# Keys and queries of all heads projected ahead of the masks, scores issued ahead of later maxima, and a head's six expert parts summed on GpSimd

**Profiler page.** The page is one execution under the profiler, slowest core; times in us unless marked ns, Lnnn a source line. Parts: engine busy times, 40 slices in busy tenths (PEclk is TensorE's granted clock), DMA queues, the critical chain, the costliest instruction groups (busy, mean ns, idle before and its releaser), DMA issues.

```text
span 302.7 us, 6154 instructions; the slowest of 8 cores (298.3 to 302.7 us)
## 1 busy us (share of the span) xinstructions
PE 260.6 (86%) x2302; PEld 203.5 (67%) x2302; DVE 195.6 (65%) x534; ACT 101.1 (33%) x235; POOL 63.9 (21%) x96
## 2 busy tenths in 40 slices
PE   6598396789949899999999778978798989999995
PEld 2484384789727466788956234856577659999994
DVE  2899989644583977067785264365438628876776
ACT  1345141332225567952314123413324212111210
POOL 2759900220181000011102236021223010000000
PEclk9689779998986999999989577577759999888989
DMA  6899000000000036000000004822346200770000
GB/s 194 234 268 328 14 0 1 2 0 2 1 1 2 1 112 225 3 2 2 1 1 0 2 0 159 311 86 77 153 158 208 111 0 16 240 253 17 0 2 17
DMA packets 6717, 24.28 MB, mean 80 GB/s; under 512 B 1184, under 2 KB 1440, under 8 KB 6176
## 3 DMA queue, kind: packets, MB, share of 16 engines
q1 hardware_dynamic: 6400, 22.40, 22.5%
q10 hardware_dynamic: 288, 1.49, 1.7%
HBM read 23.70 MB, written 0.13 MB: 79 GB/s over the span
## 4 chain that ended last, share of the span: by engine, by line
PE 59%; DVE 25%; issue 6%; POOL 4%; ACT 2%; DMA 2%; SPq 0%; POOLq 0%; DVEq 0%; ACTq 0%
PE psum L777 53%; DVE area L1519 4%; DVE area L1469 3%; DVE area L1663 2%; DVE area L1347 2%; PE psum L909 2%; PE psum L793 1%; DMA X<-in_x_dram 1%; POOL small_work L1840 1%; DVE H L1803 1%; DMA w_fexp<-area 1%; POOL area L1956 1%; PE psum L1021 1%; DVE area L1475 1%; DVE area L1449 1%
## 5 line engine op out<-in xcount | busy, mean ns | idle before, releaser
L777 PE MATMUL psum<-area 128*64 128x65 f32 (+7 forms) x1248 | 103.4, 283 | 4.4 <-DVE area L1388 1.4
L777 PEld LDWEIGHTS psum<-area 128*64 128x64 f32 (+5 forms) x1248 | 85.6, 156 | 22.3 <-issue 7.9
L1840 POOL TENSOR_TENSOR small_work<-small_work,pw 128x1 f32<-128x1 f32 (+1 forms) x16 | 9.2, 578 | 114.6 <-DVE small_work L1274 80.7
L777 PE MATMUL psum<-identb 128*128 128x512 bf16 x70 | 21.9, 459 | 3.5 <-POOL identb L2022 2.0
L1519 DVE TENSOR_REDUCE area<-psum 128x2 f32<-128x512 f32 x32 | 19.8, 674 | 6.7 <-PE psum L777 6.7
L753 ACT ACTIVATE area<-psum 128x128 f32<-128x128 f32 x34 | 9.4, 277 | 38.3 <-PE psum L777 37.2
L709 ACT ACTIVATE area<-psum 128x512 f32<-128x512 f32 x24 | 12.6, 598 | 25.6 <-PE psum L777 25.6
L616 ACT ACTIVATE area<-psum 128x512 f32<-128x512 f32 x32 | 17.3, 600 | 4.6 <-PE psum L777 4.5
L1663 DVE TENSOR_REDUCE area<-psum 128x2 f32<-128x512 f32 x24 | 15.0, 679 | 5.7 <-PE psum L777 5.7
L909 PE MATMUL psum<-identb,area 128*96 128x128 bf16 x128 | 11.9, 255 | 6.7 <-DVE area L1469 6.5
L777 PEld LDWEIGHTS psum<-identb 128*128 128x128 bf16 x70 | 7.7, 112 | 14.4 <-issue 5.8
(11 more groups left out here) (281 smaller groups left out, 426.7 us busy)
## 6 DMA issues: line engine op xcount, KB each, us to landing
area<-in_experts_dram SPq DMA_DIRECT2D x31, 384.0 KB, 4.6
w_mamba<-in_mamba_dram SPq DMA_DIRECT2D x1, 2816.0 KB, 13.7
w_mamba<-in_mom_dram SPq DMA_DIRECT2D x1, 2440.0 KB, 10.9
w_fexp<-in_fexp_dram SPq DMA_DIRECT2D x1, 2056.0 KB, 21.1
w_w_in<-in_w_in_dram ACTq DMA_DIRECT2D x1, 1288.0 KB, 8.2
w_w_in<-in_experts_dram SPq DMA_DIRECT2D x3, 384.0 KB, 4.8
w_ctx<-in_ctx_dram SPq DMA_DIRECT2D x1, 512.0 KB, 3.6
w_rot<-in_rot_dram SPq DMA_DIRECT2D x1, 512.0 KB, 15.7
```

Of the source, the lines that this page charges most:

```text
L777: return nc.tensor.matmul(out, lhsT, rhs, start=first, stop=last)
L1840: nc.gpsimd.tensor_tensor(out, base, pw[:, 0:out.shape[-1]], ALU.pow).then_inc(*K.step("pool", name))
```

**Starting point.**

| what | value |
| --- | --- |
| time, median of 3 runs | 303.7 us (303.05 to 304.08) |
| the profiled execution | 304.43 us, span 302.7 us on core 4 (cores 298.3 to 302.7) |
| busy over the span | PE 260.6 us, DVE 195.6, ACT 101.1, POOL 63.9 |
| chain that ended last | PE 59%, DVE 25%, issue 6%, POOL 4%, ACT 2%, DMA 2% |
| 150 to 160 us | PE busy 9.65 of 10, DVE 7.21, granted clock 0.92 |
| 160 to 170 us | PE busy 7.99, DVE 5.69, granted clock 0.88 |
| 170 to 180 us | PE busy 7.83, DVE 4.35, granted clock 0.67 |
| 180 to 190 us | PE busy 8.87, DVE 4.38, granted clock 0.67 |
| 190 to 230 us, in tens | PE busy 9.92, 8.06, 7.10, 9.22; granted clock 0.59, 0.66, 0.77, 0.72 |
| 230 to 240 us | PE busy 9.87, granted clock 1.00 |

**Reference program.**

```python
x = x + L0_attn(layernorm(x))      # a state-space mixer and a gated MLP
x = x + L0_xattn(layernorm(x))     # attention to a context, 32 heads
x = x + L0_ffn(layernorm(x))       # 8 low-rank experts
x = x + L1_attn(layernorm(x))      # the block below
x = x + L1_xattn(layernorm(x))
x = x + L1_ffn(layernorm(x))       # 32 routed experts and a shared one

# L1_attn: H, D, R, S, K, EV = (8, 32, 6, 2, 2, 2); b=4, t=256, DV=64
q = (hidden_states @ Wq).reshape(b, t, H, D).transpose(2, 0, 1, 3)
k = (hidden_states @ Wk).reshape(b, t, H, D).transpose(2, 0, 1, 3)
v = (hidden_states @ Wv).reshape(b, t, H, DV)
scores = softmax(einsum('hbtd,dn->hbtn', q, Wgate))
w, idx = top_k(scores, K);  w = w / sum(w)
full = one_hot weights at idx + S; full[..., :S] = 1 / S; full = full / sum(full)
rw = full.transpose(3, 1, 2, 0);  mask = (rw != 0)
qe = einsum('hbtd,hde->hbte', q, Wq_exp) ...   # one query, one key per expert
ke = einsum('hbtd,hde->hbte', k, Wk_exp) ...
qe, ke, ve = qe * mask, ke * mask, v * mask
attn = softmax(einsum('rbqhd,rbkhd->rbhqk', qe, ke) / D ** 0.5)
o = einsum('rbhqk,rbkhd->rbqhd', attn, ve)
o = einsum('rbthd,rbth->bthd', o, rw)          # the sum over a head's experts
o = o * silu(hidden_states @ Wg)
return o.reshape(b, t, 512) @ Wo
```

**Change tried.**

- The dummy matmuls: 14 become 1 ahead of turning the second 128 normalised rows, 10 become 2 ahead of the first maxima, 1 becomes 4 ahead of the first scores; those ahead of turning the masks go with that turn.
- The mask is read from the selection itself, before the weights are normalised (that follows later, in `routed`). It is copied over the 32 columns of each expert in bf16 (`kept`) and turned by four matmuls with the identity, where before it was transposed, copied and multiplied with the constant `spread`.
- The keys stay unmasked in SBUF (`KR`, by ScalarE), and VectorE multiplies them with the masks in PSUM; before, ScalarE copied the masks and VectorE multiplied the keys in PSUM. For head 0 VectorE makes the bf16 keys as well.
- Keys are projected two and four heads at a time and queries four at a time, alternating between heads that lie on different 32 rows; all are done by the end of head 0's turn.
- In a head's turn the scores of head n come ahead of the maxima of head n + 2.
- GpSimd sums the six experts of heads 0 to 6 in three additions, where VectorE had one reduction; choosing the core's own rows of x is moved behind head 1's values.

```diff
-WARM = dict(start=12, fT=5, fr=3, aT=14, amT=1, aem=1, as0=10, at0=1, aoF=4, tT=4,
+WARM = dict(start=12, fT=5, fr=3, aT=1, aem=1, as0=2, at0=4, aoF=4, tT=4,
             tout=3, eT=9, gate_up=3)
...
+        kept = [sb(f"kept{k}", [P, NT, AR, AD], BF16) for k in range(HSLOTS)]
         below = sb("below", [P, 4, 4])
         lower = sb("lower", [P, MG, MG])
-        spread = sb("spread", [P, AH * 2, RH * AD], BF16)
...
-        b.MK = view(0, 3296, [P, NT, AH, AR])
-        b.MKT = view(0, 3392, [P, T], BF16)
...
         late = packs["fexp"]
-        b.QE = [shaped(late[0:SHIFT, 256 * k:256 * (k + 1)], (ARP, P)) for k in range(HSLOTS)]
-        b.KE = [shaped(late[0:SHIFT, 1024 + 512 * k:1024 + 512 * (k + 1)], (ARP, T)) for k in range(HSLOTS)]
-        b.NM = [shaped(late[0:SHIFT, 3072 + 128 * k:3072 + 128 * (k + 1)].bitcast(BF16), (ARP, P))
-                for k in range(HSLOTS)]
-        b.QEB = [view(0, 7872 + 128 * k, [SHIFT, ARP, P], BF16) for k in range(2)]
+        b.QE = [shaped(late[0:SHIFT, 256 * k:256 * (k + 1)], (ARP, P)) for k in range(AH)]
+        b.KE = [shaped(late[0:SHIFT, 2048 + 512 * k:2048 + 512 * (k + 1)], (ARP, T)) for k in range(HSLOTS)]
+        b.KR = [view(0, 4032 + 512 * k, [SHIFT, ARP, T]) for k in range(AH)]
+        b.NM = [view(0, 8128 + 128 * k, [SHIFT, ARP, P], BF16) for k in range(HSLOTS)]
         b.KEB = [view(0, 8640 + 256 * k, [SHIFT, ARP, T], BF16) for k in range(2)]
+        b.QEB = [view(0, 10192 + 128 * k, [SHIFT, ARP, P], BF16) for k in range(AH)]
+        b.QEP = [shaped(late[0:SHIFT, 512 * k:512 * (k + 1)], (2 * ARP, P)) for k in range(AH // 2)]
+        b.QEBP = [view(0, 10192 + 256 * k, [SHIFT, 2 * ARP, P], BF16) for k in range(AH // 2)]
...
+        def kept_of(h):
+
+            return b.MK[:, :, h, :].unsqueeze(3).broadcast_to([P, NT, AR, AD])
...
+            def queries_low(p):
+                act.wait_ge(*K.ready("tensor", ("aeq", p)))
+                nc.scalar.copy(b.QEBP[p].rearrange("p e t -> p (e t)"), K.bank(("aeq", p))[0:SHIFT, :]).then_inc(
+                    *K.step("scalar", ("qe_low", p), frees=("aeq", p)))
+
+            def queries(p):
+                act.wait_ge(*K.ready("tensor", ("aeq", p)))
+                nc.scalar.copy(b.QEP[p].rearrange("p e t -> p (e t)"), K.bank(("aeq", p))[0:SHIFT, :]).then_inc(
+                    *K.step("scalar", ("qe", p), frees=("aeq", p)))
+
+            def raw_keys(h):
+                act.wait_ge(*K.ready("tensor", ("aek", h)))
+                nc.scalar.copy(b.KR[h].rearrange("p e t -> p (e t)"), K.bank(("aek", h))[0:SHIFT, :]).then_inc(
+                    *K.step("scalar", ("raw", h), frees=("aek", h)))
...
-                mom_masks(0)
-                mom_masks(1)
-                mom_queries(2)
-                mom_masks(2)
-                mom_masks(3)
+                queries(0)
+                queries_low(1)
+                queries(1)
                 act.wait_ge(*K.ready("tensor", "ag"))
                 nc.scalar.activation(b.AG[:, :], K.bank("ag"), ACT.Tanh, scale=0.5).then_inc(*K.step("scalar", "thag"))
+                raw_keys(2)
+                raw_keys(3)
+                for p in range(2, AH // 2):
+                    queries_low(p)
+                    queries(p)
                 for n in range(AH):
-                    if n + 3 < AH:
-                        mom_queries(n + 3)
                     for g in range(RH):
                         mom_weights(n, g)
-                    if n + 4 < AH:
-                        mom_masks(n + 4)
+                    if n == 0:
+                        for h in range(HSLOTS, AH):
+                            raw_keys(h)
                 gated_out("aoF_first", 0, A_FIRST)
...
+                    mom_queries(0)
+                    mom_raw_keys(0, 2)
+                yield
+                ps = take(("av", i))
+                mm(ps, b.AT[:, 0, own_of(i)], w_av[:, 0, :], True, False)
+                if i == NT - 1:
+                    mom_masks(0)
+                mm(ps, b.AT[:, 1, own_of(i)], w_av[:, 1, :], False, True).then_inc(*K.step("tensor", ("av", i)))
+
+            def mom_queries(h):
+
+                m = RH * AD
+                banks = [take(("aeq", h // 2 + n), VALUE_BANKS) for n in range(2)]
+                pe.wait_ge(*K.ready("vector", "own_queries"))
+                for n in range(2):
+                    if n:
+                        pe.wait_ge(*K.ready("tensor", ("aeq_first", h)))
                     for e in range(ARP):
-                        last = mm(ps[0:m, e * width:(e + 1) * width], w_t[r, kk, e * m:(e + 1) * m], src[r, kk, :])
-                    last.then_inc(*K.step("tensor", (n, h)))
+                        for z in range(2):
+                            r, at = part_of((h + 2 * z + n) % 4), (ARP * n + e) * P
+                            last = mm(banks[z][0:m, at:at + P], w_aeq[r, h // 4, e * m:(e + 1) * m], b.AQO[r, h // 4, :])
+                            if e == ARP - 1:
+                                last.then_inc(*K.step("tensor", ("aeq", h // 2 + z) if n else None))
+                    if n == 0:
+                        K.name_last("tensor", ("aeq_first", h))
+
+            def mom_raw_keys(h, n):
+
+                m = RH * AD
+                banks = [take(("aek", h + z)) for z in range(n)]
+                pe.wait_ge(*K.ready("scalar", ("ak", NT - 1)))
+                for e in range(ARP):
+                    for z in range(n):
+                        r = part_of((h + z) % 4)
+                        last = mm(banks[z][0:m, e * T:(e + 1) * T], w_aek[r, h // 4, e * m:(e + 1) * m], b.AK[r, h // 4, :])
+                        if e == ARP - 1:
+                            last.then_inc(*K.step("tensor", ("aek", h + z)))
 
             def mom_masks(h):
 
-                m = RH * AD
                 ps = take(("aem", h))
                 if h == 0:
                     stay_warm(ps, "aem")
-                pe.wait_ge(*K.ready("scalar", ("mask_rows", NT - 1)))
+                pe.wait_ge(*K.ready("pool" if h else "vector", ("kept", h)))
                 for e in range(ARP):
-                    last = mm(ps[0:m, e * T:(e + 1) * T], spread[:, 2 * h + e, :], b.MKT[:, :])
+                    for i in range(NT):
+                        last = mm(ps[0:RH * AD, e * T + i * P:e * T + (i + 1) * P],
+                                  kept[h % HSLOTS][:, i, RH * e:RH * (e + 1), :].rearrange("p r d -> p (r d)"),
+                                  identb[:, :])
                 last.then_inc(*K.step("tensor", ("aem", h)))
...
             def mom_heads():
 
-                mom_masks(0)
+                mom_max(0)
                 mom_masks(1)
-                mom_max(0)
-                mom_operands(2)
+                ps = take("ag")
+                pe.wait_ge(*K.ready("pool", "own_turned"))
+                times_rows(ps, b.ATO, w_ag).then_inc(*K.step("tensor", "ag"))
+                mom_turn_max(0)
+                mom_raw_keys(2, 2)
+                mom_masks(2)
+                mom_queries(HSLOTS)
                 mom_max(1)
-                mom_turn_max(0)
-                mom_masks(2)
-                mom_masks(3)
-
-                pe.wait_ge(*K.ready("pool", "own_turned"))
-                times_rows(take("ag"), b.ATO, w_ag).then_inc(*K.step("tensor", "ag"))
-                mom_turn_max(1)
                 for n in range(AH):
+                    mom_scores(n)
+                    if n == 0:
+                        mom_turn_max(1)
+                        mom_masks(3)
+                        mom_raw_keys(HSLOTS, HSLOTS)
                     if n + 2 < AH:
                         mom_max(n + 2)
-                    if n + 3 < AH:
-                        mom_operands(n + 3)
-                    mom_scores(n)
+                    if n + HSLOTS < AH:
+                        mom_masks(n + HSLOTS)
                     if n >= 1:
                         mom_weigh(n - 1)
                     if n + 2 < AH:
                         mom_turn_max(n + 2)
-                    if n + 4 < AH:
-                        mom_masks(n + 4)
                 turn_rows("aoF_first", b.AO[:, 0:A_FIRST * P], K.ready("vector", "a_gated_first"))
                 mom_weigh(AH - 1)
...
                 chain(nc.vector.scalar_tensor_tensor(out=sel, in0=rk, scalar=1.5, in1=pr, op0=ALU.is_lt, op1=ALU.mult))
+                chain(nc.vector.tensor_scalar(b.MK[:, i, :, AS:AR], sel, 0.0, None, ALU.not_equal), ("a_mask", i))
+                if i == NT - 1:
+                    nc.vector.tensor_copy(kept[0][:, :, :, :], kept_of(0)).then_inc(*K.step("vector", ("kept", 0)))
+                if i == 0:
+                    routed(i)
+
+            def routed(i):
+
+                sel = b.r2d[i][2]
+                tot, inv = b.r1[i][1:3]
...
-                nc.vector.tensor_scalar(mk, rw, 0.0, None, ALU.not_equal).then_inc(*K.step("vector", ("a_mask", i)))
```

(144 more changed lines are left out.)

52 lines of the change are left out of this document (14 added, 38 removed).

**After the run.** The edit saved 7.0% of the run time.

The changed kernel takes 282.9 us (281.0 to 284.66, 4 runs) where the kernel before takes 303.73 us (303.05 to 304.08): a ratio of 0.9296, 95% interval 0.9218 to 0.9374, or 21 us less. One of the four runs (284.66 us) was a slow one, in which four of the cores lagged at a lower clock, and the ratio is taken without it. The profiled execution took 284.38 us with a span of 282.6 us on core 4.

What follows compares the result with a forecast made beforehand. TensorE was taken to set the pace from 155 to 240 us at a granted clock of 0.6 to 0.8, VectorE's maxima second; 303.7 less 8 ahead of the loop and 7 in it gave 289 us, range 281 to 297.

Steps and rivals of the forecast that it cites:

- dropping dummies gives 2.9 us and about 3 us: Ahead of the loop: cutting 14 dummies to one saves 2.9 us; dropping eight of ten before the first maxima, about 3.
- The strongest contrary case: Without dummies the clock stays near 0.6 through all heads, GpSimd's additions delay the next combine: about 306 us; slower 0.04.
- the mask is ready earlier: Ahead of the loop: mask ready after the selection, some 2.3 us earlier; an added copy costs about half a microsecond.
- issuing scores ahead of later maxima recovers about 3 us: In the loop: scores wait 4.9 us for banks held by maxima; issued earlier they lose about 3 of it.
- the sum on GpSimd is worth about 2 us: In the loop: VectorE loses seven reductions, 5.8 us in all, of which perhaps 2 lay on the path.
- alternating row groups hides 2 us, the doubled mask matmuls cancel it: Key projections, 7.1 us: alternating over row groups may hide 2, about cancelled by the doubled number of mask matmuls.
- GpSimd's later choice of rows of x gives 1 to 2 us: In the loop's sum: GpSimd choosing the rows of x later brings 1 to 2 us more.

**Why the prediction was right in its number and wrong in its reasons.**

The forecast was 289 us, from 281 to 297, as a sum of eight microseconds ahead of the heads' loop and seven in it; measured were 282.9 us against 303.73 us, 21 us less. The direction held, and the time lies in the range, 6 us below the number. Most of the terms did not hold, and the largest source was not among them. "The loop" is the stretch from the first to the last weighed values of the eight heads, and a round of it is one head's turn; "the turned rows" are the second 128 normalised rows, whose transposition opens the stretch ahead of it.

**The main cause.** The keys and queries of all heads are projected before the loop, which falls from 42.9 to 29.6 us (medians of the cores): 13.3 of the 21 us. In the kernel before, a round took banks from the ring of six for three maxima, two projections and then three scores, so that two banks of the scores were those of the maxima, and the scores waited for VectorE to finish reading them, 4.9 us in all on core 4; in that rhythm TensorE's granted clock swung between 0.50 and 0.82 (core 0, 195 to 215 us). After the change no projection stands between maxima and scores, the wait is gone, and the clock is 1.00 on core 0 from 190 us to the end of the loop. Shown by a run: a variant of the new kernel with the old order of maxima and scores took 0.933 of the kernel before, with a loop of 30.0 us. Merely passing over two banks between maxima and scores in four rounds, with no work added, raised that to 0.971 (11.5 us more) and the loop to 42.0 us. Of the 12 us in the loop 5.7 were idle time of TensorE itself; the rest was the same work at a clock of 0.72 instead of 0.92. The new kernel with only the projections put back into its loop was not run, so that the new path of the masks has a share in the shorter loop is not excluded.

**How much of it is the clock.** On core 1 the loop fell from 43.13 us at a mean clock of 0.70 to 29.36 us at 0.93, while TensorE's idle time in it hardly changed (4.06 and 3.51 us). Length times clock is 30.2 before and 27.3 after, so only 2.9 us at full clock were removed; at the old clock these 27.3 would take 39.0 us. By this estimate, which lets idle time grow with a lower clock too, some 4 of the 13.8 us are waits and moved work, and nearly 10 are the clock. A run agrees: the kernel before with five dummy matmuls in each of four waits, its dependencies untouched, took 294.68 us instead of 299.56 (0.9809, 0.9736 to 0.9881) and had a loop of 35.3 us at a clock of 0.93 (core 1). Within the new kernel, cores 3 and 4 need 32.6 and 32.8 us for the loop where the six others need 28.8 to 31.2; core 4's clock fell again to 0.66 between 200 and 210 us, and its mean was 0.83. The Trainium skill, "TensorE: Matmul & The Clock Gate", section "A second HAM failure mode: psum-queue depth-cycling", tells of a kernel in which cycling through PSUM banks lets TensorE idle briefly between groups so often that its clock falls and rises again; the trace of the kernel before agrees, with gaps of 1.4 to 1.8 us ahead of the scores and a clock of 0.50 to 0.84 in stretches of 5 us, both on core 4 between 200 and 225 us. The run of the next paragraph does not fit gaps alone.

**Removing the waits alone was not enough.** With the projections left in the loop of the kernel before but issued behind the scores, the waits shrank to 0.3 to 0.6 us and the time stayed (ratio 0.9989, 0.9948 to 1.003). TensorE's idle time in the loop was 3.3 us, as in the new kernel, yet the loop took 41.8 us at a mean clock of 0.73, and TensorE was busy 4.72 and 5.00 of 5 us in two stretches at 0.50 (core 0). That the projections must leave the rounds does not follow either, as the dummies in the waits brought the clock back with the projections in place. Which property of a round holds the clock down was not isolated.

**Step: dropping dummies gives 2.9 us and about 3 us.** This failed. With the dummies alone cut in the kernel before (14 to 1 ahead of turning the rows, 10 to 2 ahead of the first maxima) the time was 1.0033 of it (0.9991 to 1.0074); with the old numbers put back in the new kernel it was 280.63 us, ratio 0.9318 (0.9249 to 0.9387) against 0.9296. The dummies did stand on the path, and the rows are turned 2.5 to 3 us earlier without them, but the clock then falls to 0.56 to 0.67 (core 0) and the work behind takes the time back. The strongest contrary case named this danger, that the clock stays low with the dummies gone; it came true ahead of the loop and not in it.

**Step: the mask is ready earlier.** The forecast had 2.3 us here, less a copy of half a microsecond. The mask does follow VectorE's selection of the experts at once (at 161.04 us, 0.18 us long), and its copy takes 0.36 us. With the old numbers of dummies put back in the new kernel, it takes 10.9 us from the turned rows to the first maxima instead of 15.6. That is 4.7 us, more than the forecast, at a higher clock (1.00 on core 4 from 165 to 170 us, 0.76 before). What the mask's path alone gave was not measured. The sum of 8 us ahead of the loop is near the measured 9.7 us (the first values are weighed at 184.0 us instead of 193.7), but the dummies gave nothing to it (with their old numbers the first values come at 184.2 us): it comes from this stretch and from a faster one behind the first maxima, where for instance the gate projection of the core's own rows takes 1.94 us instead of 3.75 (core 4).

**Step: issuing scores ahead of later maxima recovers about 3 us.** This gave nothing in the new kernel: with the maxima put back ahead, the time was 282.0 us (0.933, 0.9244 to 0.9416). The forecast read the wait rightly and put its end down to the order; with the projections gone, the wait stays away in either order. What the order alone would do with the projections still in the loop was not run.

**Step: the sum on GpSimd is worth about 2 us.** This failed. With VectorE's reduction back the time was 278.96 us (0.9262, 0.9196 to 0.9327). VectorE has slack in the new loop, busy 24.85 of 29.55 us (core 0) even with the reductions.

**Step: alternating row groups hides 2 us, the doubled mask matmuls cancel it.** The key projections fell from 7.1 us busy for six heads to 3.6 us for eight, more than said, while the mask matmuls went from 4.4 to 3.8 us (core 4). Both groups also ran at another clock, so the shares were not separated.

**Step: GpSimd's later choice of rows of x gives 1 to 2 us.** This was not undone by itself. The trace before does not show it: from 167 to 241 us on core 4 only 0.6 us of TensorE's idle time and none of VectorE's are put down to GpSimd.

That the time fell into the range was in good part luck: of the forecast's 15 us about 11 stood for terms that, undone one at a time, measured nothing (dummies 2.9 and 3, order 3, sum 2), and 13 us came in the loop, by the estimate above most of them from a clock that the sum had left out.

**What to carry to other kernels.**

Where several steps take buffers in turn from one ring, count how many are taken between two steps that follow each other closely: here two projections between maxima and scores made the scores wait for the maxima's reader, though the scores depend on neither. Ask of each gap on TensorE not only how long it is but what clock the rows behind it run at, and price removed dummies at that clock too; here the gap's own microseconds were the smaller part. Check the clock after a wait has been taken away, as in one run it did not come back. A wait can be tested for both by passing over buffers, which adds no work, and by filling it, which removes none of the dependency.

**What the runs showed of the hardware that was not expected.**

- A TensorE busy 5.00 of 5 us can run at a granted clock of 0.50 for a whole stretch (kernel before with the projections behind the scores, core 0, 200 to 205 us), while five 512-column dummies in each of four waits kept it at 1.00 from 200 us to the end of the loop (core 1), with the same work and the dummies besides.
- The same program keeps its clock on some cores and loses it on others: in the new kernel the loop took from 28.8 to 32.8 us across the eight cores of one execution.
- Two loops with the same idle time of TensorE, 3.3 us, ran at mean clocks of 0.92 (new kernel, 29.6 us) and 0.73 (kernel before with the projections behind the scores, 41.8 us).
- Eighteen dummy matmuls more in the new kernel moved the time by less than the intervals (0.9318 against 0.9296): what they cost in time they gave back in clock.
